# State-space layer joined with the second expert layer in one block, attention's norm interleaved with its first products, and blocks closed without draining GpSimd

## The edit

1. Every block is opened with `no_gpsimd_drain=True`.
2. The state-space layer no longer has a block of its own. Its programs run at the start of the second expert layer's block, and are handed the routing's steps. The last state-space batch (`last_batch`) is interleaved with the norms, gate products, selections and first scatter of routing chunks 0 and 1, and with the norms of chunks 2 and 3. The remaining chunks follow in the old loop, which begins at chunk 2. The routing's memsets and iotas on GpSimd stand ahead of the state-space work; the padding of the FP4 setup stands behind the routing. The state-space semaphores are cleared by GpSimd behind the last scatter.
3. Attention's norm goes by `bn_stats`/`bn_aggr` on VectorE and one `activation` per tile with scale and bias on ScalarE, in place of a centring on VectorE, squares on ScalarE and a multiplication on VectorE. The loop is unrolled; the 16 products of the first half of the batches start when four chunks are transposed, and the later chunks are transposed between groups of four products.

```diff
-    with nc.Block() as block:
+    with nc.Block(no_gpsimd_drain=True) as block:
...
 def moe_layer(nc, k, layer, loads=None):
+        ssm = None
+        if layer:
+            held = nc.snapshot_sems()
+            with ExitStack() as shared:
+                shared.enter_context(nc.sbuf_tensor("route_first", [P, ROUTE_ROOM], FP32))
+                ssm = ssm_layer(nc, k, shared)
+            k.ssm.retired = list(nc.allocated_since(held)) + k.ssm.setup_sems
...
 # moe_route, sync
+            sp.wait_ge(k.ssm.sem.o_ready, B)
             fp4_setup_sync(nc, k, sp)
...
 # moe_route, tensor
-        transposes(0)
-        for c in range(CHUNKS):
+            transposes(0)
+        else:
+            ssm.tensor(pe, steps)
+        for c in range(begun, CHUNKS):
             logits(c)
...
 # moe_route, gpsimd
+        if layer == 0:
+            begin()
+            ssm_patterns(nc, k, pool)
+        else:
+            ssm.gpsimd(pool, steps)
+        for c in range(layer, CHUNKS):
+            scatter(c)
+        if layer:
+            pool.wait_ge(k.fp4.loaded, 16 * (2 * IK + 1))
+            nc.clear_and_free_semaphores(k.ssm.retired)
...
 # ssm_layer, tensor
+        def last_batch():
+            b, u = B - 1, 1
+            cb_pair(b, u, 0)
+            mix_quad(b - 1, 1 - u, 1)
+            route.transposes(0)
+            cb_pair(b, u, 1)
+            pe.wait_ge(q.xtok_ready, b + 1)
+            project_out(b - 1)
+            route.logits(0)
+            route.transposes(1)
+            cb_pair(b, u, 2)
+            route.before_me(0)
+            mix_quad(b, u, 0)
+            cb_pair(b, u, 3)
+            route.logits(1)
+            route.transposes(2)
+            mix_quad(b, u, 1)
+            route.before_me(1)
+            project_out(b)
...
 # ssm_layer, scalar
+        def last_batch():
+            b = B - 1
+            route.deviation(0)
+            route.normalised(0)
+            square_y(b - 1)
+            route.columns(0)
+            route.deviation(1)
+            route.second_rows(0)
+            route.normalised(1)
+            route.deviation(2)
+            route.columns(1)
+            route.second_rows(1)
+            route.normalised(2)
+            square_y(b)
+            route.deviation(3)
...
 # ssm_layer, vector
+        def last_batch():
+            b, u = B - 1, 1
+            route.moments(0)
+            masked_pair(b, u, 0)
+            route.scale(0)
+            gate_y(b - 1, 1 - u)
+            route.moments(1)
+            masked_pair(b, u, 1)
+            route.scale(1)
+            out_variance(b - 1)
+            route.select(0)
+            route.running(0)
+            out_scaled(b - 1)
+            masked_pair(b, u, 2)
+            route.moments(2)
+            route.positions(0)
+            masked_pair(b, u, 3)
+            route.scale(2)
+            route.select(1)
+            route.running(1)
+            gate_y(b, u)
+            route.moments(3)
+            route.positions(1)
+            out_variance(b)
+            out_scaled(b)
...
 # ssm_layer, gpsimd
+        def last_batch():
+            root_out(B - 2)
+            route.scatter(0)
+            root_out(B - 1)
+
+        route.begin()
+        batch_loop(pool, batch, last_batch)
...
 # attention_layer, tensor
-                    for n in range(ALL):
+                    for c in range(HALF_CHUNKS + 1):
+                        transposes(c)
+                    pe.wait_ge(q.loaded, 32)
+                    for n in range(ALL):
+                        project(n)
+                        if n % 4 == 3 and HALF_CHUNKS + 1 + n // 4 < CHUNKS:
+                            transposes(HALF_CHUNKS + 1 + n // 4)
...
 # attention_layer, scalar
+                    normalised(0)
+                    for c in range(CHUNKS):
+                        if c + 1 < CHUNKS:
+                            normalised(c + 1)
+                        copy_xt(c)
+                        if c >= HALF_CHUNKS:
+                            evict(4 * (c - HALF_CHUNKS))
+                            evict(4 * (c - HALF_CHUNKS) + 2)
+                    for n in range(AH, ALL, 2):
+                        evict(n)
...
 # attention_layer, vector
+                    moments(0)
+                    for c in range(CHUNKS):
+                        if c + 1 < CHUNKS:
+                            moments(c + 1)
+                        shifted(c)
+                    for n in range(1, ALL, 2):
+                        copy_out(dve, lambda o, i: nc.vector.tensor_copy(o, i), q.p_dve, n)
```

More of the change, by code:

```diff
@@ L284, in moe_layer @@
         first = moe_consts(nc, k, t, ctx) if layer == 0 else None
-        route, ffn, join = moe_route(nc, k, layer, t, ctx, first), moe_blocks(nc, k, layer, t), moe_combine(nc, k, layer, t, ctx)
-        with nc.Block() as block:
+        route, ffn, join = moe_route(nc, k, layer, t, ctx, first, ssm), moe_blocks(nc, k, layer, t), moe_combine(nc, k, layer, t, ctx)
+        with nc.Block(no_gpsimd_drain=True) as block:
             @block.sync
@@ L328, in load_block_weights, with moe_route @@
     engine.dma_start(t.w[:, b % WBUFS, :].bitcast(FP32), m.wpack[ds(e, 1)].rearrange("n p w -> (n p) w")).then_inc(m.w_in[b % WBUFS], 16)
-def moe_route(nc, k, layer, t, ctx, first):
+def moe_route(nc, k, layer, t, ctx, first, ssm):
     m = k.moe
@@ L356, in moe_route @@
     base = layer * CHUNKS
+    begun = 2 * layer
     def over_tiles(ap):
@@ L413, in transposes @@
             pe.wait_ge(m.xn_ready, base + c + 1)
+            if layer and c < 2:
+                pe.wait_ge(k.ssm.sem.zs_ready, B)
+                pe.wait_ge(k.ssm.sem.bcl_ready, 4 * B)
             if c >= 2:
@@ L421, in logits @@
             pe.wait_ge(m.xt_ready, base + c + 1)
+            if layer and c == 0:
+                pe.wait_ge(k.ssm.sem.w_ready, 2 + 6 * B)
             if c:
@@ L500, in scalar @@
             act.wait_ge(m.eps_set, 1)
[L501 to L504, removed]
+            deviation(0)
+            normalised(0)
+            deviation(1)
+        else:
+            steps = Names()
+            steps.deviation, steps.normalised, steps.columns, steps.second_rows = deviation, normalised, columns, second_rows
+            ssm.scalar(act, steps)
+        for c in range(begun, CHUNKS):
             columns(c)
@@ L658, in gates, with begin @@
             nc.vector.tensor_tensor(t.gates[:, :, 1], ex[:, :], t.gates[:, :, 0], ALU.mult).then_inc(m.gates_ready, 1)
[L660 to L666, removed]
+        def begin():
+            nc.vector.memset(cum[:, 0, :], 0.0).then_inc(m.cum_ready, 1)
+            dve.wait_ge(m.cum_ready, layer * (CHUNKS + 1) + 1)
         if layer == 0:
+            begin()
+            moments(0)
+            scale(0)
+            moments(1)
             dve.wait_ge(m.gate_in, 32)
-        for c in range(CHUNKS):
+        else:
+            steps = Names()
+            steps.begin, steps.moments, steps.scale, steps.select = begin, moments, scale, select
+            steps.running, steps.positions = running, positions
+            ssm.vector(dve, steps)
+        for c in range(begun, CHUNKS):
             if c + 1 < CHUNKS:
@@ L682, in vector @@
                     next_pads(1)
+        if layer:
+            fp4_setup_pads(nc, k, dve)
         tables()
@@ L691, in gpsimd, with begin, scatter @@
     def gpsimd(pool):
[L692 to L703, removed]
+        def begin():
+            nc.gpsimd.memset(pad[:, :, :, :], 0.0).then_inc(m.pool_const, 1)
+            nc.gpsimd.memset(rows[:, :, :, D + 1:], 0.0).then_inc(m.pool_const, 1)
+            nc.gpsimd.iota(rows[:, :, :, D].bitcast(INT32), pattern=[[1, TOP], [TOP * P, TILES]], base=0, channel_multiplier=TOP)\
+                .then_inc(m.pool_const, 1)
+            pool.wait_ge(m.pool_const, 4 * layer + 1)
+            nc.gpsimd.iota(pad[:, :, :, D].bitcast(INT32), pattern=[[CW, PADS], [1, CT]],
+                           base=PAIRS_ALL + layer * (EXTRA + E) * CW, channel_multiplier=CT)\
+                .then_inc(m.pool_const, 1)
+            pool.wait_ge(m.pool_const, 4 * layer + 4)
+        def scatter(c):
             pool.wait_ge(m.rows_ready, base + c + 1)
@@ new lines, in ssm_layer, with batch_loop @@
+    q.cv_ready, q.xs_ready, q.zs_ready, q.bch_ready = sems("cv_ready xs_ready zs_ready bch_ready")
+    q.bcl_ready, q.xst_psum, q.xtok_ready = sems("bcl_ready xst_psum xtok_ready")
+    q.d_psum, q.w_ready, q.g_psum, q.gm_ready = sems("d_psum w_ready g_psum gm_ready")
+    q.y_psum, q.yd_own, q.yg_ready, q.yq_ready, q.o_psum = sems("y_psum yd_own yg_ready yq_ready o_psum")
+    q.ovar_ready, q.orstd_ready, q.o_ready, q.x_own = sems("ovar_ready orstd_ready o_ready x_own")
+    def batch_loop(engine, batch, last_batch):
+        batch(-1, 1, mixes=False, gates=False)
+        batch(0, 0, gates=False)
+        with engine.Fori(0, (B - 4) // 2) as i:
+            batch(2 * i + 1, 1)
+            batch(2 * i + 2, 0)
+        batch(B - 3, 1, ahead=2)
```

(236 more changed lines are left out.)

812 lines of the change are left out of this document (298 added, 514 removed).

## The program it belongs to

```python
x = L0_attn_hidden                                    # (16, 256, 128)
x = x + 0.5 * _L0_ffn_ref(_layernorm(x), ...)         # 8 experts, top 2, gelu, norm of the result
x = x + _L0_attn_ref(_layernorm(x), ...)              # state space: rms, W_in, conv, decay mixing, gate, rms, W_out
x = x + 0.5 * _L0_ffn_ref(_layernorm(x), ...)
x = x + 0.5 * _L1_ffn_ref(_layernorm(x), ...)         # FP4 blocks of 16, silu(gate) * up, down
x = x + _L1_attn_ref(_layernorm(x), w_qkvw, w_out)    # qkvw = x @ w_qkvw, 16 x 16 scores per token
x = x + 0.5 * _L1_ffn_ref(_layernorm(x), ...)
```

```python
# an expert layer
logits = (x @ gate_w + gate_b) / TEMP
topk_vals, topk_idx = jax.lax.top_k(logits, TOP_K)
...
out = jnp.einsum('bse,bsed->bsd', gate_probs, expert_out)
```

## The kernel as it stood

| | us |
|---|---|
| median of 3 runs | 1688.63 |
| lowest and highest | 1687.58, 1691.36 |
| the profiled execution's own time | 1689.03 |
| its span in the profile | 1687.3 |
| mean granted TensorE clock | 0.825 of full speed |

### Its profile

How to read it: one execution, slowest core, us unless ns; L and a number is a source line. 1 busy time by engine, 2 the same in 40 slices (tenths; PEclk the granted TensorE clock), 3 DMA queues, 4 the chain that set the end, 5 groups by cost and what they waited for, 6 DMA issues and landing times. The chain is left out here.

```text
span 1687.3 us, 21976 instructions
## 1 busy us (share of the span) xinstructions
PE 1159.0 (69%) x6670; PEld 935.5 (55%) x6670; DVE 1194.4 (71%) x2543; ACT 755.3 (45%) x1476; POOL 845.0 (50%) x766
## 2 busy tenths in 40 slices
PE   4629990368888788885529980377656999956774
PEld 4518870256666666665428870155433888853453
DVE  6737766577868787755647756589746999947893
ACT  4318875355554646443228865233344121213331
POOL 5735663333323333313745662266522989824673
PEclk9999995588888878775559995688858999987888
DMA  7756753000000000001157753000000001110001
GB/s 239 239 208 219 276 191 111 1 1 1 0 0 0 0 0 0 0 1 33 54 210 242 267 180 107 0 1 0 1 8 0 13 15 22 25 25 1 0 1 50
DMA packets 75422, 115.78 MB, mean 69 GB/s; under 512 B 28320, under 2 KB 55568, under 8 KB 68432
## 3 DMA queue, kind: packets, MB, share of 16 engines
q1 hardware_dynamic: 63536, 95.79, 17.7%
q0 software_dynamic: 9088, 18.89, 3.2%
q10 hardware_dynamic: 2720, 0.18, 0.1%
HBM read 77.90 MB, written 36.93 MB: 68 GB/s over the span
## 5 line engine op out<-in xcount | busy, mean ns | idle before, releaser
L906 POOL DMA_INDIRECT moe_z<-moe_arena x156 | 163.6, 1049 | 141.5 <-DVE moe_arena L881 102.4
L708 POOL DMA_INDIRECT moe_xg<-moe_arena,route_idx x128 | 127.2, 994 | 64.5 <-issue 36.3
L873 DVE TENSOR_TENSOR moe_rounded<-moe_arena,moe_rounded 128x512 fp32r<-128x512 f32 (+1 forms) x184 | 112.6, 612 | 57.9 <-ACT moe_arena L840 55.2
L1676 POOL TENSOR_TENSOR ssm_l_aul<-ssm_upto,ssm_l_al 128x1024 fp32r<-128x1024 f32 x32 | 89.3, 2808 | 95.6 <-DVE ssm_l_al L1554 95.6
L2254 POOL TENSOR_TENSOR attn_v<-attn_e,attn_qkvw 128x1024 f32<-128x1024 f32 x64 | 112.3, 1787 | 28.1 <-ACT attn_e L2316 14.8
L2282 PE MATMUL attn_sum<-attn_v,const_ident 128*128 128x256 f32 x512 | 115.1, 381 | 0.5
L840 ACT ACTIVATE moe_arena<-moe_banks,moe_w 128x512 f32<-128x512 f32 (+1 forms) x184 | 114.2, 623 | 0.0
L1856 PE MATMUL fp_g_ps<-fp_wg,fp_xqt 128*128 128x352 f32 x128 | 66.8, 611 | 55.9 <-DVE fp_h L1983 44.2
L2282 PEld LDWEIGHTS attn_sum<-attn_v,const_ident 128*128 128x128 f32 x512 | 95.4, 190 | 15.5 <-POOL attn_v L2254 3.4
L839 ACT ACTIVATE moe_rounded<-moe_banks,moe_w 128x512 fp32r<-128x512 f32 (+1 forms) x138 | 86.3, 625 | 31.9 <-PE moe_banks L790 20.9
L1439 ACT ACTIVATE ssm_l_w<-ssm_l_d 128x512 f32<-128x512 f32 x96 | 57.4, 598 | 83.5 <-PE ssm_l_d L1308 60.0
(11 more groups left out here) (362 smaller groups left out, 3925.7 us busy)
## 6 DMA issues: line engine op xcount, KB each, us to landing
moe_w<-moe_wpack SPq DMA_DIRECT2D x46, 1032.0 KB
moe_arena<-moe_xg SPq DMA_DIRECT2D x32, 264.0 KB, 4.8
moe_wpack<-moe_rounded SPq DMA_DIRECT2D x8, 1024.0 KB, 4.8
moe_arena<-moe_z SPq DMA_DIRECT2D x16, 512.0 KB, 3.9
moe_xg<-moe_arena SPq DMA_DIRECT2D x20, 264.0 KB, 6.0
moe_arena<-in_L_ffn_w_dram SPq DMA_DIRECT2D x16, 256.0 KB, 5.6
moe_z<-moe_arena POOLq DMA_INDIRECT x156
moe_xg<-moe_arena,route_idx POOLq DMA_INDIRECT x128
```

Of the source, the lines that this page charges most:

```text
L708: nc.gpsimd.indirect_dma_start(m.xg[:, :], bass.IndirectOffsetOnAxis(ap=idx[:, j, i:i + 1], axis=0), rows[:, j, i, :], None).then_inc(m.sc ...
L873: nc.vector.tensor_tensor(hl[:, i, cols], h[:, i, cols], hh[:, i, cols].bitcast(FP32), ALU.subtract).then_inc(m.hl_ready, 1)
L906: nc.gpsimd.indirect_dma_start(m.z[:, :], bass.IndirectOffsetOnAxis(ap=xb[:, b % XBUFS, i, D:D + 1].bitcast(INT32), axis=0), orow[:, b % O ...
L1676: nc.gpsimd.tensor_tensor(aul[:, t, :, :], m.upto[:, :].unsqueeze(1).broadcast_to([P, HEADS, P]), al[:, t, :].bitcast(FP32).unsqueeze(2).b ...
```

## A guess before measuring

Chains, not any single engine, were taken to bound the stretches that change. The terms 10 + 20 - 2 + 11 = 39 us took 1688.6 to 1650 us, range 1636 to 1666.

## Measured

Run time went down by 2.4%.

| | before | after |
|---|---|---|
| median, us | 1689.99 (4 runs, 1687.58 to 1692.68) | 1650.4 (4 runs, 1648.18 to 1652.19) |
| ratio | | 0.9764, interval 0.9744 to 0.9784 |
| span of the profiled execution, us | 1687.3 | 1649.9 |
| mean granted TensorE clock | 0.825 | 0.835 |
| VectorE busy, us (share) | 1194.4 (71%) | 1186.7 (72%) |

The kernel is 2.4% faster. TensorE, ScalarE and GpSimd are busy for as long as before, to within 2.1 us each; VectorE is busy for 7.7 us less, all of it in attention's first block (34.6 us before, 26.9 after). Most of what went away is waiting.

The account below looks back on a forecast made before the run.

Parts of the forecast that it names:

- The three mechanisms: Block closings after the expert layers, 10 us; routing in the second expert layer, 20 - 2; attention's first stage, 11 us less.
- The drain: Closings of both expert layers: VectorE's idle 6.04 and 6.01 us are mostly the dropped GpSimd drain; 2 x 5 = 10 us.
- Routing: Second expert layer: GpSimd's 64 indirect transfers set the pace and start within the last state-space batch; 20 us less, 2 back.
- seven chunks then end at 846 us: 20 us less: Second expert layer's routing: second chunk starts about 775 us, seven chunks of 8 x 1.26 us follow, ending before about 867.
- The 2 us for the fills ahead of the first state-space norm: State-space start: fills that GpSimd now does ahead of the first norm take back 2 us.
- Attention: Attention's first stage: products begin after four chunks, near 15 us instead of 28; 11 us less, 49 left.
- the products stretched by 4 us: Attention's first stage: the other four norms share ScalarE with the first 16 evictions and stretch those by 4 us.
- The way to a slower kernel: Idle 6 us not drain, last state-space batch delayed as much as routing gains, attention's products at lower clock; slower: chance 0.03.
- slow products: Attention: TensorE, broken into smaller pieces, runs its products at the lower clock, 32 x 0.86 us more.
- Its 1700 us: Whole kernel's time if the strongest way to the other side came true; chance of slower 0.03.

## Looking back

### Why the prediction was right, and where its terms were off

What made the kernel 37.4 us faster by the two traces is three things: the GpSimd drain behind the two expert layers is gone (5.6 us each: with the drain alone dropped both idle times fell from 6.0 to 0.4 us, and the kernel was 12.5 us faster), routing's first steps are done inside the last state-space batch (13.7 us from that batch's norm to the experts' last indirect transfer), and attention's first block is shorter (14.7 us: put alone into the kernel before, it made it 15.7 us faster). The two FP4 layers and the rest gave back about 2 us. The forecast was 1650 us and the measurement 1650.4. The three mechanisms were right, but that the number fits to 0.4 us is luck: routing brought 4.3 us less than forecast (13.7 for 18), attention 3.7 more (14.7 for 11), the drain 1.2 more, and the 2 us given back elsewhere stood in no term.

**The drain: forecast 10 us, measured 11.2.** The reading was that an idle time of 6 us where no engine has work, only behind the layers with indirect transfers, is the drain. It was: 5.6 us at each place, for the 5 estimated.

**Routing: forecast 20 us less 2, measured 13.7.** The mechanism was right: one scatter per 1.26 us sets the pace, and its start is what counts. With the layers merged but the last batch finished first, GpSimd waited 15.14 us between its last root and the first scatter, and some 12 of the 13.7 us were gone. The size was off at three places.

- The step "seven chunks then end at 846 us: 20 us less" compared a time on the clock with the 867 us of before (21 us, by these figures). The second chunk's scatter did start near the forecast 775 us, at 773.03, and the last issue ended at 845.2. But 5.5 us of that had been gained ahead of the last state-space batch, nearly all by the first drain, which the sum already held. From the last batch's norm on, the last scatter came 16.3 us sooner (155.0 us instead of 171.3), not 20. This double count is the main miss.
- Nothing was set against what stands beside the scatter. The token rows are loaded when the scatter and the padding fills have landed, and the last four fills are queued behind four weight loads of 1 MB each. Before, the fills landed 2.8 us after the last scatter's start (868.8 and 866.03 us), and the scatter itself 0.3 us later. The scatter's end has since moved 21.8 us forward and the fills only 18 (826.64 us instead of 844.63 for the first), because they wait for tables that VectorE makes. So now the fills end the wait, at 850.1 us, 5.9 us after the last scatter's start, and the rows follow the scatter by 6.84 us instead of 3.97. With three of the four weight loads put behind the first rows, the fills landed ahead of the last scatter, the rows followed it by 3.1 us, and the experts ended 3.7 us sooner after it. The end of routing was thus no longer set by GpSimd's pace but by DMA traffic that starts when VectorE has made the tables. The Trainium skill, "Perfetto Trace Analysis", section "DMA Instruction — SWDGE (GPSIMD)", says that the profile's end of such an instruction is the end of making its descriptors, not of moving its data. The trace agrees where the scatter's landing ends the wait: it does so 3.1 us after the last scatter's start in the kernel before and 2.3 us after it with the weight loads moved, while the scatter's own row is 0.95 us long.
- The 2 us for the fills ahead of the first state-space norm were not paid. They were put behind the first two norms, in a gap of GpSimd: from the first state-space instruction to the first scaled norm it takes 5.9 us before and after.

**Attention: forecast 11 us, measured 14.7.** The forecast had the first product 15 us after the first norm instead of 28, and the products stretched by 4 us. Those terms give 13 - 4 = 9 us, not the 11 that went into the sum. The first product came after 12.9 us, since a chunk took ScalarE 2.02 us, not 2.4; and from there to the last copy's end it took 32.1 us, as against 31.3 before. The stretch was 0.8 us. ScalarE had 0.69 us of idle time between two copies, because TensorE makes only one product per 0.86 us; the norms of the later chunks went into that. With the new norm but all products behind it, the block took 50.8 us, so 9.0 us are the cheaper norm and 5.7 the early products.

**The way to a slower kernel did not come.** It asked for an idle time that was not the drain (it was), a last batch delayed by as much as routing gained, and slow products. Its 1700 us do not follow from its terms either: with 11 us off, 27.5 on for the slow products and 2 on for the fills, 1688.6 becomes about 1707. The last batch was in fact stretched by 10 us (83.9 us from its norm to its last store, 73.6 with the routing behind it), but the scatter of the first chunk ran meanwhile. TensorE's mean granted clock from the first product to the last copy was 0.93 (0.92 before), near the 2.4 GHz level.

**Still open.** The first FP4 layer takes 167.0 us before and 168.2 after, with TensorE busy for 110.1 us instead of 107.7 on the same 512 products and a granted clock of 0.81 instead of 0.82. It took 168.2 to 168.3 us in all three kernels with routing interleaved, and 166.9 to 167.3 in the four without, the one merged but not interleaved among them. No run isolated the cause.

### What to carry to other kernels

Put every term of a sum on one clock: when an early stage gets faster, measure later stages from a mark inside the kernel, or the early gain is counted twice. When an engine's pace sets a stage and its work is started sooner, look at what it runs into at its end; here the gain met padding fills queued behind the weight loads, and issuing only the first block's weights ahead of the first rows took 3.7 us off the wait. Before a gain is put down to an edit, look whether it arises behind the edited place: the run with the weights moved was 6.7 us ahead when the experts ended, and 3.1 us of this arose before the edited place, where TensorE had the higher granted clock. Idle time at the meeting of blocks, with nothing running, is cheap to test with one flag.

### What was not expected of the hardware

- Closing a block with the drain costs 5.6 us at the two block ends that have indirect transfers by GpSimd before them, and nothing that can be seen at the three others (VectorE idle for 0.38, 11.08 and 0.32 us with it, 0.46, 11.25 and 0.39 without). That the transfers are the reason fits this and was not isolated.
- One indirect scatter took 2.10 us to issue, against a median of 0.96, about 8 us after the first fills, as the DMA engines' share rose from 0.71 to 0.98. It took 2.08 us with three of the four weight loads moved away, where the share was 0.97 at that place, and 1.68 us in the kernel before. So a crowd of transfers may slow GpSimd's issue, but no run had it without the crowd.
- Small transfers were held up by large ones issued ahead of them on the same queue: the last four fills (264 KB each) landed 10.3 us after they had been issued behind 4 MB of weights, and 4.1 us after with 1 MB.
- VectorE was busy for 10.4 of the last 29 us of the state-space layer before (741 to 770 us) and for 23.5 of the last 39 us after (735 to 774 us). Some 13 us more work in time that was mostly idle still stretched the batch by about 10 us. That its idle time was latency between engines, so that an inserted step delays the next one of its chain, is argued and was not tested.
